# A shared up product in the low-rank stage, a shared sum behind the copies, and two score products ahead of the values

## The chip, the cores and the metric

The kernel runs on one core of a Trainium2 chip. Five engines take part, each with its own queue of instructions that it works off in order: TensorE (PE, matrix products; its weight loads are shown as PEld), VectorE (DVE), ScalarE (ACT), GpSimd (POOL) and SyncE (SP, which issues most DMAs). They wait for each other through semaphores. The metric is the time of one execution in microseconds (us), lower is better. The kernel before takes 1089.24 us, the median of three runs (1088.88 to 1089.26).

## The reference

A network of two layers over 8 sequences of 256 tokens with 256 channels. Each layer has an attention-like part and a feed-forward part, each wrapped as `x = x + layernorm(part(layernorm(x)))`:

```python
x = x + _layernorm(_L0_attn_ref(_layernorm(x), ...))  # state-space mixer, then a gated feed-forward of width 1024
x = x + _layernorm(_L0_ffn_ref(_layernorm(x), ...))   # x @ W.T plus low-rank experts
x = x + _layernorm(_L1_attn_ref(_layernorm(x), ...))  # causal attention, 16 heads of 16
x = x + _layernorm(_L1_ffn_ref(_layernorm(x), ...))   # 64 routed experts, 4 per token, plus 2 shared ones
```

The parts that the change touches:

```python
# _L0_ffn_ref: the low-rank stage
out = x_flat @ W.T
probs = softmax(x_flat @ gate_w.T)                  # 8 experts, the best 2 are kept, weights times 16
h = einsum('th,erh->etr', x_flat, A)
lora = einsum('etr,eor->to', h * wmat.T[:, :, None], B)
return out + lora
# _L1_attn_ref: attention
q, k, v = split_heads(x @ Wq + bq), split_heads(x @ Wk + bk), split_heads(x @ Wv + bv)
attn = softmax(where(causal, q @ k.T / 4, -inf))
return (attn @ v) @ Wo + bo
# _L1_ffn_ref, its shared experts
sg, su = einsum('nd,sfd->nsf', flat, sh_gate_w), einsum('nd,sfd->nsf', flat, sh_up_w)
out = out + einsum('nsf,sdf->nd', silu(sg) * su, sh_down_w)
```

All arithmetic that matters here is in 32-bit floats.

## The kernel before, in words

**Rounds.** The 2048 tokens go through in four rounds of 512 (r = 0 to 3). A round runs the mixer, its feed-forward part (G gate and U up products of width 1024 in 8 pieces, F the down product), the low-rank stage and the attention. The routed and shared experts of a round are not worked in that round: their small pieces are spread as filling over the next round (so all of it happens in r = 1 to 3 for the round before), and those of the last round, with the routed experts, follow in a tail.

**Order.** Nothing schedules the work but the text: each engine has a block in which its instructions are written in the order in which it takes them. `BankPlan` holds, for each of the eight PSUM banks of 512 columns, the list of products that will use it in turn; `plan.before(key)` is the wait of a product for the bank's earlier user to be read out ("drained"), `plan.full(key)` the wait of a reader.

**Shared experts.** `shared_hidden(g, j, d)` (product at L1088) makes for one half g of the 512 hidden columns and one half j of the 512 tokens the gate product SG and the up product SU, four matrix products of 128x256 each. There are four such pieces, in the order of `SHARED = [(0, 0), (1, 0), (0, 1), (1, 1)]`; one stands ahead of the feed-forward part and three between its G and U products (`ffn_steps`). ACT puts silu(SG) into `sg` (two buffers, by turns), DVE multiplies it by SU (`shared_gate`, L1966) into `shared`. `shared_down` (L1103) multiplies by the down weights in the low-rank stage: the first tile of half 0 ahead of that stage's second half, its second tile and half 1 behind the low-rank additions. ACT copies the results to `tmp` (`shared_sum`, L1566), from where a DMA stores them. Half 1 of `shared_down` waits until both SU pieces of half 1 have been multiplied.

**Low-rank stage.** For each half j of the tokens: PE transposes (L982), ACT copies the result to `uT` (L1541), PE multiplies by the weights, gate and A in one product (L1320), ACT copies the gate logits to `lg0` (L1682), DVE picks two experts (from L2271 on) and scales the A products into `hw`. Then for each half PE turns `hw` (L1328), ACT copies it to `hwT` (L1692) and PE adds the B product to the bank (L1332). Before the first half PE makes the product "table" for the routing (`add_to_table`, L1125, bank 7), which DVE adds to its sums in `add_rows` (L2058).

**Norms.** DVE has no power instruction that it uses here: it writes the variance (`ask`, L2079), POOL raises it to -1/2 (L1752), and DVE waits for that (`answered`). After `answered` in the low-rank stage come the sums of L2119 and L2307.

**Attention.** The 16 pairs of heads go through a loop over n. `scores(n, k)` makes the score products S of pair n (masks at L1388, products at L1402 and L1405) and with a lag of five the turned scores ST of pair n - 5 (L1413, L1416). DVE takes row maxima of S (`maxima`, L2376). After four pairs PE turns the maxima (`turn_maxima`, L1426, into the bank NM) and DVE adds them to the queries (`keep_maxima`, L2386); ST of these pairs waits for that. `values(j)` makes the values of half j (L1372), which DVE moves to `v_pad` (`keep_values`, L2336). `fillers` places the four query and key products of the second half (L1348). Pair n uses the banks 4 and 5 (n = 0, 2), 2 and 3 (odd n) or 6 and 7 (even n from 4 on); the values of half 1 use bank 6.

## Time and profile before

| | |
|---|---|
| median of the runs | 1089.24 us (1088.88 to 1089.26) |
| the profiled execution: its time, its span | 1088.81 us, 1087.1 us |
| PE busy | 1003.4 us, 92% of the span |
| DVE, ACT, POOL busy | 783.4, 548.1, 393.3 us |
| granted TensorE clock, mean | 0.988 of full speed |

The page gives busy times over the whole span. The span is that from the first to the last instruction; the execution's time is 1.7 us longer. A 32-bit matrix product stands in the trace as two PE records, so the four products of one SU are eight records. A row of the timeline gives the start, the time until the last record of the row has ended, the engine, the line, and in square brackets how long the engine had been idle and what released it. The three rounds r = 1 to 3 repeat each other at a distance of 243 us; the rows below are from r = 1 unless a start says otherwise.

### The profile page before, as it was taken

The numbers are of one execution on the slowest core, as the hardware profiler recorded it, in microseconds if no ns is written. First come the engines' busy times: TensorE is split into PE (matmuls) and PEld (weight loads), VectorE is DVE, ScalarE is ACT, GpSimd is POOL, SyncE is SP. The second block draws the span as 40 slices with busy tenths as digits, with TensorE's granted clock in tenths as the row PEclk, the third lists the DMA queues.
The fourth block names the chain that finished last, engine by engine and source line by source line (L and its number), as shares of the span: only waits on it lengthen the run. The fifth ranks groups of instructions, "written<-read, shape, count | busy, mean of one in ns | idle before, by whom it ended". The sixth has DMA issues, their size and how long they took to land.

```text
span 1087.1 us, 22200 instructions
## 1 busy us (share of the span) xinstructions
PE 1003.4 (92%) x8288; PEld 612.8 (56%) x8288; DVE 783.4 (72%) x1763; ACT 548.1 (50%) x1178; POOL 393.3 (36%) x605
## 2 busy tenths in 40 slices
PE   6999899889999999989999999989999999899776
PEld 3455546654545666654555666655455666657542
DVE  4889725778889755778889756779888636677425
ACT  3888620346888321446888321446888311531302
POOL 3476301132676011132666011132766101131752
PEclk9999999999999999999999999999999999999978
DMA  6899500003445000003444000004445804005667
GB/s 222 291 293 316 157 1 20 1 2 101 146 140 143 2 1 20 20 2 111 137 147 136 1 1 20 20 2 126 132 137 168 180 1 117 20 2 155 190 216 290
DMA packets 74746, 113.84 MB, mean 105 GB/s; under 512 B 6167, under 2 KB 64542, under 8 KB 73744
## 3 DMA queue, kind: packets, MB, share of 16 engines
q1 hardware_dynamic: 71952, 104.63, 31.6%
q0 software_dynamic: 1536, 3.60, 1.1%
q10 hardware_dynamic: 1152, 4.19, 1.0%
q8 instruction: 66, 1.08, 0.4%
q14 instruction: 40, 0.33, 0.1%
HBM read 93.60 MB, written 19.40 MB: 104 GB/s over the span
## 4 chain that ended last, share of the span: by engine, by line
PE 64%; DVE 14%; ACT 8%; issue 7%; POOL 4%; DMA 2%; SPq 1%; DVEq 0%; POOLq 0%; ACTq 0%
PE bank L991 25%; PE bank L1088 5%; PE bank L1181 4%; PE bank L1300 3%; DVE hf L1926 3%; PE bank L1198 2%; PE bank L1103 2%; PE bank L1004 2%; DMA x<-cum_dram 2%; PE bank L1348 2%; PE bank L1402 2%; PE bank L1405 1%; DVE nmax L2376 1%; POOL rs L1752 1%; PE bank L1360 1%
## 5 line engine op out<-in xcount | busy, mean ns | idle before, releaser
L991 PE MATMUL bank<-uT,w_in 128*128 128x512 f32 (+1 forms) x584 | 272.9, 607 | 3.9 <-DVE hf L1940 3.3
L1926 DVE SCALAR_TENSOR_TENSOR hf<-bank,conv_w,hf 128x510 f32<-128x510 f32 (+2 forms) x224 | 162.5, 744 | 34.4 <-ACT nmax L1599 20.1
L991 PEld LDWEIGHTS bank<-uT,w_in 128*128 128x128 f32 (+1 forms) x584 | 102.7, 188 | 124.0 <-issue 92.4
L1752 POOL TENSOR_TENSOR rs<-ve,half 128x2 f32<-128x2 f32 x56 | 38.9, 695 | 273.4 <-DVE ve L2079 273.2
L1582 ACT ACTIVATE hf<-bank,conv_b,conv_w 128x512 f32<-128x512 f32 x128 | 99.2, 775 | 51.3 <-PE bank L991 50.9
L991 PE MATMUL bank<-uT,w_gu 128*128 128x512 f32 x224 | 98.5, 594 | 0.0
L1181 PEld LDWEIGHTS bank<-hf 64*64 64x64 f32 x2048 | 74.1, 133 | 36.9 <-issue 31.5
L1181 PE MATMUL bank<-hf 64*64 64x128 f32 (+3 forms) x2048 | 88.2, 304 | 7.3 <-POOL hf L1815 3.2
L1560 ACT ACTIVATE xc<-bank 128x512 f32<-128x512 f32 x44 | 26.3, 597 | 104.1 <-PE bank L991 77.0
L2376 DVE TENSOR_REDUCE nmax<-bank 128x2 f32<-128x256 f32 (+1 forms) x128 | 65.0, 553 | 17.7 <-PE bank L1405 15.8
L991 PEld LDWEIGHTS bank<-uT,w_gu 128*128 128x128 f32 x224 | 42.5, 191 | 47.7 <-issue 47.2
L1815 POOL TENSOR_TENSOR hf<-hf,yg 128x506 f32<-128x506 f32 x52 | 65.8, 1266 | 2.4 <-issue 2.4
L1798 POOL TENSOR_TENSOR x<-x,late_keys 128x256 f32<-128x256 f32 x64 | 46.5, 748 | 48.3 <-DMA x<-cum_dram 48.3
L2195 DVE TENSOR_TENSOR turned_p<-dec,bank 128x768 f32<-128x768 f32 x64 | 58.6, 947 | 4.4 <-ACT dec L1639 3.6
L1940 DVE SCALAR_TENSOR_TENSOR hf<-bank,conv_w,hf 128x508 f32<-128x508 f32 x80 | 59.7, 747 | 2.8
L1088 PE MATMUL bank<-uT_moe,w_sgu 128*128 128x256 f32 x256 | 57.7, 380 | 0.0
L1300 PE MATMUL bank<-w_dn,hf 128*128 128x256 f32 x256 | 55.9, 379 | 0.0
L1541 ACT ACTIVATE uT<-bank 128x256 f32<-128x256 f32 x24 | 7.9, 381 | 92.4 <-PE bank L982 92.4
L1088 PEld LDWEIGHTS bank<-uT_moe,w_sgu 128*128 128x128 f32 x256 | 48.6, 191 | 10.2 <-issue 4.3
L1300 PEld LDWEIGHTS bank<-w_dn,hf 128*128 128x128 f32 x256 | 48.8, 190 | 8.2 <-issue 1.9
L2222 DVE TENSOR_TENSOR hf<-xc,bank 128x512 f32<-128x512 f32 x32 | 22.0, 687 | 39.9 <-PE bank L991 35.3
L1824 POOL TENSOR_SCALAR_AFFINE_SELECT turned_p<-turned_p 128x256 f32<-128x256 f32 x48 | 19.5, 429 | 82.0 <-ACT turned_p L1720 82.0
(356 smaller groups left out, 2161.1 us busy)
## 6 DMA issues: line engine op xcount, KB each, us to landing
hf<-cum_dram SPq DMA_DIRECT2D x32, 384.0 KB, 3.5
dec<-cum_dram SPq DMA_DIRECT2D x32, 384.0 KB, 3.9
tmp<-cum_dram SPq DMA_DIRECT2D x32, 384.0 KB, 3.6
x<-cum_dram SPq DMA_DIRECT2D x32, 384.0 KB, 4.0
y_dram<-xf SPq DMA_DIRECT2D x16, 512.0 KB, 6.2
w_in<-in_w_in SPq DMA_DIRECT2D x1, 3584.0 KB, 11.5
w_in<-in_w_egu SPq DMA_DIRECT2D x6, 512.0 KB, 10.6
w_in<-y_dram ACTq DMA_DIRECT2D x5, 512.0 KB, 9.4
```

The costliest lines, as they stand in the source:

```text
L991: mm = pe.matmul(plan[key][0:n, :], w[:, k, cols], uT[:, k, :], start=k == 0, stop=k == DC - 1)
L1088: mm = pe.matmul(plan.of(key, d)[:, i * HALF:(i + 1) * HALF], w_sgu[:, k, o + i * P:o + (i + 1) * P], uT_moe[:, k, j * HALF:(j + 1) * HALF ...
L1181: return pe.matmul(cb[keys, e, first:(SEQ, TRI)[j // 2]], B[:, o + j * KEYS:o + (j + 1) * KEYS], C[:, o + j * KEYS:o + SEQ], start=True, s ...
L1300: mm = pe.matmul(plan[("F", j)][:, i * D:(i + 1) * D], hf[:, f, t * P:(t + 1) * P], w_dn[:, f, :], start=f == 0, stop=f == FF // P - 1)
L1582: act.activation(dst, plan[key][:, :], ACT.Identity, bias=conv_b[:, j:j + 1], scale=conv_w[:, j, TAPS - 1:TAPS]).then_inc(tap0.sem, 1)
L1752: pool.tensor_tensor(rs[:, cols], ve[:, cols], half[:, cols], ALU.pow).then_inc(rstd_ready.sem, 1)
L1798: pool.tensor_tensor(diagonal, diagonal, late_keys[:, :].unsqueeze(1).broadcast_to([P, 2, P]), ALU.add).then_inc(masked.sem, 1)
L1815: pool.tensor_tensor(x, x, last_product, ALU.add).then_inc(conv_sum.sem, 1)
L1926: ins = dve.scalar_tensor_tensor(d, x, conv_w[:, j, TAPS - 1 - s:TAPS - s], d, ALU.mult, ALU.add)
L1940: dve.scalar_tensor_tensor(d, x, conv_w[:, j, TAPS - 1 - s:TAPS - s], d, ALU.mult, ALU.add)\
L2195: dve.tensor_tensor(sc[g % 4], dec[:, d:d + 2, :], both_cb[g % 2][:, :, 0:TRI], ALU.mult).then_inc(plan.drains(("CB", p, b)), 1)
L2376: ins = dve.tensor_reduce(nmax[:, n // 4 % 2, i, col:col + 33:32], S[:, :, cols], AX.X, ALU.max, negate=True)
```

## The change

Three pieces of code move; no product, copy or sum is added or taken away.

1. In r = 1 to 3 the last shared piece, (1, 1), is split. Its gate product stays in the feed-forward part. Its up product stands in the low-rank stage, between the first half's low-rank products and the first tile of `shared_down`. On bank 7 it now comes behind "table". DVE multiplies it (`shared_gate`) in the wait for POOL of the first low-rank half, and `add_rows` stands in the wait for POOL of the second feed-forward half.
2. In r = 1 to 3 ACT's `shared_sum(0)` stands behind the copies of the second half's `hwT` instead of ahead of them.
3. In all four rounds `values(1)` and DVE's `keep_values(1)` stand behind the scores and maxima of pair 3 instead of pair 1, the filler ("Q", 0, 1) goes from n = 4 to n = 3, and `turn_maxima(0)` stands ahead of the scores of pair 4 instead of behind them.

```diff
@@ BankPlan
                 for n, gj in enumerate(SHARED[1:]):
                     plan.use(("SG", gj), 6, r - 1)
+                    if gj == SHARED[3]:
+                        plan.use("table", 7, r - 1)
                     plan.use(("SU", gj), 7, r - 1)
                     if n == 0:
                         plan.use("pos", 6, r - 1)
-                plan.use("table", 7, r - 1)
@@ PE
+            def shared_up(g, j, d):
+                shared_hidden(g, j, d, ("SU",))
+
-            def shared_hidden(g, j, d):
+            def shared_hidden(g, j, d, names=("SG", "SU")):
 
                 for name, o in (("SG", 2 * g * P), ("SU", SHF + 2 * g * P)):
+                    if name not in names:
+                        continue
...
-                        shared_hidden(*f, r - 1)
+                        shared_hidden(*f, r - 1, ("SG", "SU") if f != SHARED[3] else ("SG",))
...
                             if k == DC - 1:
                                 mm.then_inc(plan.fills(("L", t)), 1)
+                    if r > 0 and j == 0:
+                        shared_up(1, 1, r - 1)
...
-                fillers = {4: ("Q", 0, 1), 5: ("K", 0, 1), 6: ("Q", 1, 1), 7: ("K", 1, 1)}
+                fillers = {3: ("Q", 0, 1), 5: ("K", 0, 1), 6: ("Q", 1, 1), 7: ("K", 1, 1)}
...
+                    if n == 4:
+                        turn_maxima(0)
                     scores(n if n < APAIRS else None, n - LAG if LAG <= n < APAIRS + LAG else None)
-                    if n >= 4 and n % 4 == 0 and n <= APAIRS:
+                    if n > 4 and n % 4 == 0 and n <= APAIRS:
                         turn_maxima(n // 4 - 1)
...
-                    if n == 1:
+                    if n == 3:
                         pe.wait_ge(*plan.drained(("T", "att", 1), r))
                         values(1)
@@ ACT
-                        if r > 0:
-                            shared_sum(0, r - 1)
                     for t in (2 * j, 2 * j + 1):
                         act.wait_ge(*plan.full(("LT", t), r))
                         act.activation(hwT[:, t * P:(t + 1) * P], plan[("LT", t)][:, 0:P],
                                        ACT.Copy).then_inc(plan.drains(("LT", t)), 1)
+                if r > 0:
+                    shared_sum(0, r - 1)
@@ DVE
-                    if gk == "SG":
+                    if gk == "SG" and f == SHARED[3]:
+                        late_gate = i % 2
+                    elif gk == "SG":
                         shared_gate(*f, i % 2, r - 1)
...
-                    inv_std(mv[:, H[j], 1], H[j])
+                    ask(mv[:, H[j], 1], H[j])
+                    if r > 0 and j == 1:
+                        add_rows(r - 1)
+                    answered()
                     add_scaled(j, tiles(h1, H[j]), xin).then_inc(x_free.sem, 1)
...
-                if r > 0:
-                    add_rows(r - 1)
...
                 ask(mv[:, H[0], 1], H[0])
+                if r > 0:
+                    shared_gate(*SHARED[3], late_gate, r - 1)
                 low_rank_sum(0)
...
-                    if n == 1:
+                    if n == 3:
                         keep_values(1)
```

The order of PE's instructions at the start of the low-rank stage, before (F down product, table, transposes of half 0, low-rank products, first tile of `shared_down`, transposes of half 1, low-rank products):

```order
L1300 MATMUL bank_3<-w_dn,hf 128x256 x32
L1125 MATMUL bank_7<-oh_rows,yg 128x48 x16
L982 MATMUL bank_5<-ident,u 128x128 x4
L1320 MATMUL bank<-w_lora,uT 128x392 x4
L1103 MATMUL bank_7<-w_sdn,dec 128x256 x4
L982 MATMUL bank_5<-ident,u 128x128 x4
L1320 MATMUL bank_3<-w_lora,uT 128x392 x4
```

and the same place of the changed kernel, whose line numbers are some lines higher:

```order
L1306 MATMUL bank_3<-w_dn,hf 128x256 x32
L1131 MATMUL bank_7<-oh_rows,yg 128x48 x16
L983 MATMUL bank_5<-ident,u 128x128 x4
L1326 MATMUL bank<-w_lora,uT 128x392 x4
L1094 MATMUL bank_7<-uT_moe,w_sgu 128x256 x4
L1109 MATMUL bank_7<-w_sdn,dec 128x256 x4
L983 MATMUL bank_5<-ident,u 128x128 x4
L1326 MATMUL bank_3<-w_lora,uT 128x392 x4
```

The four products of the shared up piece (L1094) stand ahead of `shared_down` and so ahead of the transposes of half 1.

DVE's order in the second half of the feed-forward part's end, before (L2079 is the question to POOL, L2119 the first instruction behind its answer, L2058 the sum `add_rows`):

```order
L2079 TENSOR_SCALAR ve<-mv 128x2
L2119 SCALAR_TENSOR_TENSOR x<-h,rs,xin 128x256 x2
L2124 TENSOR_TENSOR shift<-mv,rs 128x2
L2090 BN_STATS stats<-x 128x6 x2
L2096 BN_AGGR mv<-stats 128x2 x2
L2079 TENSOR_SCALAR ve<-mv 128x2
L2111 TENSOR_SCALAR u<-x,mv,rs 128x256 x2
L2058 TENSOR_TENSOR table<-table,bank_7 128x48
L2271 MAX mx<-lg 128x8 x2
```

and of the changed kernel:

```order
L2089 TENSOR_SCALAR ve<-mv 128x2
L2068 TENSOR_TENSOR table<-table,bank_7 128x48
L2129 SCALAR_TENSOR_TENSOR x<-h,rs,xin 128x256 x2
L2134 TENSOR_TENSOR shift<-mv,rs 128x2
L2100 BN_STATS stats<-x 128x6 x2
L2106 BN_AGGR mv<-stats 128x2 x2
L2089 TENSOR_SCALAR ve<-mv 128x2
L2121 TENSOR_SCALAR u<-x,mv,rs 128x256 x2
L2284 MAX mx<-lg 128x8 x2
```

The sum that frees bank 7 has gone from behind the norm into the first wait for POOL. In the same way L1976 of the changed kernel (the multiplication of the late up product) stands between the question L2089 and the sum L2320 of the first low-rank half.

PE's order in the attention, from the second pair's scores on, before (L1372 values of half 1, L1388 to L1405 scores, L1426 turned maxima, L1348 filler):

```order
L1372 MATMUL bank_7<-w_att,uT 128x256 x4
L1388 MATMUL bank_5<-mask_keys,mask_rows 128x2x32 x8
L1402 MATMUL bank_5<-yg,hf 128x128 x2
L1405 MATMUL bank_5<-yg,hf 128x256 x2
L1388 MATMUL bank_3<-mask_keys,mask_rows 128x2x32 x8
L1402 MATMUL bank_3<-yg,hf 128x128 x2
L1405 MATMUL bank_3<-yg,hf 128x256 x2
L1388 MATMUL bank_7<-mask_keys,mask_rows 128x2x32 x8
L1402 MATMUL bank_7<-sz,hf 128x128 x2
L1405 MATMUL bank_7<-sz,hf 128x256 x2
L1426 MATMUL bank<-ident,nmax 128x128 x2
L1348 MATMUL bank<-uT,w_att 128x256 x2
```

and of the changed kernel:

```order
L1396 MATMUL bank_5<-mask_keys,mask_rows 128x2x32 x8
L1410 MATMUL bank_5<-yg,hf 128x128 x2
L1413 MATMUL bank_5<-yg,hf 128x256 x2
L1396 MATMUL bank_3<-mask_keys,mask_rows 128x2x32 x8
L1410 MATMUL bank_3<-yg,hf 128x128 x2
L1413 MATMUL bank_3<-yg,hf 128x256 x2
L1380 MATMUL bank_7<-w_att,uT 128x256 x4
L1356 MATMUL bank<-uT,w_att 128x256 x2
L1434 MATMUL bank<-ident,nmax 128x128 x2
L1396 MATMUL bank_7<-mask_keys,mask_rows 128x2x32 x8
L1410 MATMUL bank_7<-sz,hf 128x128 x2
L1413 MATMUL bank_7<-sz,hf 128x256 x2
```

The values have gone behind the scores of pairs 2 and 3, and the filler and the turned maxima ahead of the scores of pair 4. POOL's and SP's orders are the same in both kernels.

## Rows read from the trace of the kernel before

**Rows 1.** The page, its first and fourth part.

```profile
PE 1003.4 (92%) x8288; PEld 612.8 (56%) x8288; DVE 783.4 (72%) x1763; ACT 548.1 (50%) x1178; POOL 393.3 (36%) x605
...
PE 64%; DVE 14%; ACT 8%; issue 7%; POOL 4%; DMA 2%; SPq 1%; DVEq 0%; POOLq 0%; ACTq 0%
```

**Rows 2.** Stretches: length, busy PE, PEld, DVE, ACT, POOL, clock, DMA.

```profile
361.80:405.00 43.20, 42.80 (x153) 26.95 (x152) 28.38 (x71) 12.39 (x26) 5.49 (x8) 1.00 0.00 1
...
447.00:455.00 8.00, 6.95 (x99) 4.97 (x101) 5.84 (x14) 1.10 (x3) 0.00 (x0) 1.00 0.01 2
```

**Rows 3.** The chain of waits in the feed-forward part: start, length, work.

```profile
398.32 3.45 PE bank L1088 x16
...
405.21 6.92 PE bank L1300 x32
```

**Rows 4.** Timeline of DVE at the end of the feed-forward part.

```profile
412.15 0.69 DVE L2255 TENSOR_TENSOR h<-bank,h 128x512 f32<-128x512 f32 x1 [6.15 <-PE bank L1300]
```

**Rows 5.** Timeline of PE in the low-rank stage, the last row from r = 3.

```profile
418.86 0.56 PE L1125 MATMUL bank<-oh_rows,yg 128*128 128x48 bf16 x16
...
422.89 1.89 PE L1103 MATMUL bank<-w_sdn,dec 128*128 128x256 f32 x8
...
426.00 0.66 PE L982 MATMUL bank<-ident,u 128*128 128x128 f32 x4 [1.22 <-DVE u L2111]
...
911.88 0.65 PE L982 MATMUL bank<-ident,u 128*128 128x128 f32 x4 [1.21 <-DVE u L2111]
```

**Rows 6.** Timeline of DVE in the second feed-forward half's norm.

```profile
421.94 0.88 DVE L2119 SCALAR_TENSOR_TENSOR x<-h,rs,xin 128x256 f32<-128x256 f32 x2 [0.81 <-POOL rs L1752]
...
425.86 0.20 DVE L2058 TENSOR_TENSOR table<-table,bank 128x48 f32<-128x48 f32 x1
...
426.23 0.24 DVE L2271 MAX8 mx<-lg 128x8 f32<-128x8 f32 x2 [0.17 <-DVE table L2058]
```

**Rows 7.** Timeline of DVE, second half's choice of experts.

```profile
430.17 0.24 DVE L2271 MAX8 mx<-lg 128x8 f32<-128x8 f32 x2 [1.24 <-ACT lg L1682]
```

**Rows 8.** Timeline of all engines at the low-rank additions.

```profile
433.18 0.60 ACT L1566 ACTIVATE tmp<-bank 128x512 f32<-128x512 f32 x1 [2.23 <-PE bank L1103]
...
434.00 1.13 PE L1332 MATMUL bank<-w_lb,yg 128*128 128x256 f32 x4 [0.64 <-ACT yg L1692]
...
434.94 0.88 DVE L2307 SCALAR_TENSOR_TENSOR x<-bank,rs,x 128x256 f32<-128x256 f32 x2 [0.81 <-POOL rs L1752]
434.97 3.40 PE L1103 MATMUL bank<-w_sdn,dec 128*128 128x256 f32 x15
...
439.38 0.63 PE L982 MATMUL bank<-ident,u 128*128 128x128 f32 x4 [0.80 <-issue]
```

**Rows 9.** Timelines of DVE and POOL in the feed-forward part.

```profile
382.41 0.68 DVE L1966 TENSOR_TENSOR dec<-xc,bank 128x512 f32<-128x512 f32 x1
...
382.67 1.77 POOL L1775 TENSOR_TENSOR oh_rows<-in_group,row_parts 128x256 bf16<-128x256 f32 x3 [17.63 <-DVE in_group L2021]
```

**Rows 10.** Timeline of PE and DVE at the start of the attention.

```profile
447.19 0.29 PE L1388 MATMUL bank<-mask_keys,mask_rows 32*128 32x64 bf16 x8
...
448.14 2.00 PE L1372 MATMUL bank<-w_att,uT 128*128 128x256 f32 x8
448.27 1.02 DVE L2376 TENSOR_REDUCE nmax<-bank 128x2 f32<-128x256 f32 x2 [0.52 <-PE bank L1405]
...
450.18 0.76 DVE L2336 TENSOR_TENSOR v_pad<-bank,att_rows 128x256 f32<-128x256 f32 x2 [0.89 <-PE bank L1372]
...
453.15 0.44 PE L1426 MATMUL bank<-ident,nmax 128*128 128x128 f32 x2 [1.05 <-DVE nmax L2376]
...
453.43 1.03 PE L1348 MATMUL bank<-uT,w_att 128*128 128x256 f32 x4
453.63 0.88 DVE L2386 SCALAR_TENSOR_TENSOR hf<-bank,parity,hf 128x256 f32<-128x256 f32 x2 [0.53 <-PE bank L1426]
...
454.57 0.48 PE L1413 MATMUL bank<-hf,sz 32*128 32x256 f32 x2
```

## The prediction, made before the result was known

> **What bounds the kernel now.** I read the page first: PE is busy 92% of the span, and 64% of the chain that ended last is PE's [rows 1]. That is a mean, so I went to the stages by stretches of the timeline. In the feed-forward part PE is busy 42.80 of 43.20 us and DVE 28.38; at the start of the attention PE is busy 6.95 of 8.00 and DVE 5.84 [rows 2]. So the first stage is bound by PE, and there a product that goes away is worth its whole length; in the second PE and DVE wait for each other, and only the order of the waits decides. The chain of waits confirms the first: the last shared piece, gate and up product, stands on it with 3.45 us, directly followed in PE's stream by the last G and U products and the down product [rows 3]. In the low-rank stage the timeline tells another story: PE has made the first tile of the shared down product and then stands still for 1.22 us until DVE has normed half 1 (1.21 in r = 3) [rows 5]. The change fills that hole. It pays if the hole is as long as what is put in.
>
> **Part 1, the up product in the feed-forward part (r = 1 to 3).** Gate and up product are equal: half of 3.45 is 1.73 us that PE no longer spends there [rows 3]. Is another engine late then? DVE loses a multiplication too, and has been idle for 6.15 us when the down product's first half is ready [rows 4]. What follows starts when the down product ends, so all of it comes 1.73 us earlier. Minus 1.73 per round; between 1.7 and 1.8, since the records can be read either way at their ends.
>
> **Part 1, the same product in the low-rank stage.** It has the shape of the tile of `shared_down`, eight records, 1.73 us when others follow. That tile starts at 422.89; with the up product ahead of it PE is through at 422.89 + 2 x 1.725 = 426.34. The transposes start at 426.00 now, with DVE's norm [rows 5]. So the hole takes 1.38 of the 1.73, and the transposes come 0.34 later. Is that on the path? Behind them stand ACT's copies, the low-rank products, ACT's copies of the logits, and DVE has been waiting 1.24 us for these [rows 7]: yes, plus 0.34 per round. Its bounds are 0 (the norm does not move) and 0.67 (both tiles counted with their tail, 2 x 1.89 - 3.11).
>
> The up product needs bank 7 drained of "table". Table's sixteen short products end at 419.42 [rows 5]. `add_rows` now sits in the wait that ends at 421.94 and lasted 0.81, so it starts at about 421.13; from its start to the next instruction of DVE it took 0.37 [rows 6]. It is done at 421.50, inside the wait and 1.39 us before PE asks (422.89). Cost nothing; behind PE's wait there would stand `shared_down` and the transposes, and every microsecond beyond 422.89 would cost one. That DVE is 0.37 earlier at its choice of experts is worth nothing, for it waits for ACT's logits afterwards [rows 7].
>
> DVE's late multiplication takes 0.68 [rows 9] and sits in the wait before L2307, 0.81 long [rows 8]: from 434.13 to 434.81, hidden with 0.13 to spare. `shared_down` of half 1 must wait for it: 434.81 + 0.34 + some 0.05 is 435.20. Its sixteen records last 3.45, as in [rows 3], and end at 438.65; the transposes that follow need DVE's next norm, 439.38 + 0.34 [rows 8]. A spare microsecond covers that. Without the cover (if POOL's power and the multiplication could not run side by side) it would cost 0.68 per round.
>
> One rule bears on that. The trace has this very multiplication beside POOL: it starts at 382.41, POOL's L1775 at 382.67, and it takes 0.68 [rows 9]; what POOL lost, the row doesn't tell. The Trainium skill (SBUF — State Buffer, Who interferes with whom) says that a DVE instruction with two operands from SBUF shuts out a GpSimd instruction that reads SBUF, and that one with at most one does not. The multiplication reads one operand from SBUF and one from PSUM. By the rule the 0.68 is nothing, by the trace alone it stays a bound. I take nothing.
>
> **Part 2, the sum behind the copies.** ACT's sum took 0.60 from 433.18, and PE waited 0.64 for the copies behind it before the second low-rank addition [rows 8]. With the sum behind, PE gets there at most 0.6 earlier. But what ends last is DVE's chain of norms: PE stands 0.80 before the transposes at 439.38 [rows 8]. Worth 0; the sum itself is hidden too, for the next thing that ACT is given is the copy of those transposes. If DVE did not end last, the 0.6 would be a gain.
>
> **Part 3, the attention's start (all four rounds).** Now: values of half 1 at 448.14, DVE moves them at 450.18 and only then takes the maxima of pairs 2 and 3; PE waits 1.05 for these, turns them at 453.15, DVE adds them at 453.63, and the first turned scores start at 454.57 [rows 10]. After: maxima of pair 1 end at 448.27 + 1.02 = 449.29. They free the banks of pair 3, whose scores start 0.06 later (the step from DVE's 454.51 to PE's 454.57) at 449.35 and take 0.95 (447.19 to 448.14). Values at 450.30. Eight records are 1.73, the filler's four 0.86: maxima turned from 452.89, DVE's addition 0.48 later at 453.37 (DVE is free: it gets the values 2.04 after their start, at 452.34, and needs 0.76, until 453.10). 453.37 + 0.88 + 0.06 = 454.31 against 454.57: 0.26 earlier. The scores of pair 4 wait for the values to be moved: 453.16 + 0.95 = 454.11, not last. Behind 454.57 come the fillers and the same loop, so the 0.26 is kept: 4 x 0.26 = 1.04 us. The bounds are wide for such a small term: minus 1.05 per round, if PE's whole wait at 453.15 goes, and plus 0.96, if the maxima came to be turned behind the scores of pair 4 (454.11 + 0.48 + 0.88 + 0.06 = 455.53).
>
> **The sum.** Three rounds of -1.73 + 0.34 are -4.17; with -1.04 it is -5.2 us. The profiled execution took 1088.81 (span 1087.1 and 1.7 around it), so 1083.6; the median of the runs is 0.43 above the profiled one: **1084.0 us**.
>
> **Rivals.**
> - *Given back in the low-rank stage.* The up product delays the transposes by the 0.67 of its upper bound and the late multiplication adds its 0.68 to DVE's chain: 3 x (-1.73 + 1.35) = -1.1, and nothing from the attention: 1088.1. For it: both holes are only just as long as what is put in (1.38 for 1.73, 0.81 for 0.68). Against: DVE's row beside POOL was not longer. 8%.
> - *The attention pays.* Pair 4 now waits for the values, and its scores become the last wait: 4 x 0.96 - 4.17 = -0.3: 1088.9. Against: the order puts the turned maxima ahead. 4%.
> - *Slower: bank 7.* If the up product stood in PE's queue until a sum at the old place of `add_rows` (425.86 + 0.20), it would run from about 426.10, `shared_down` behind it, and the transposes start at 426.10 + 3.45 = 429.55 instead of 426.00: 3 x (3.55 - 1.73) = +5.5, with -1.04 gives 1093.7. It decides from the point where `add_rows` ends later than 422.89; the round turns to a loss 1.39 later, at 424.28. Against: the order has it in the first wait, where 421.50 comes out. 3%.
> - *The clock.* The granted clock was 1.00, the upper level of 2.4 GHz, in the attention's start although PE stood still for 1.05 us there [rows 2, 10]. At 1.2 GHz the PE work between 449.35 and 454.31 (two scores 0.95, values 1.73, filler 0.86, turn 0.28) would last 4.8 us longer, four times, +19: 1103. 1%. The Trainium skill (TensorE: Matmul & The Clock Gate, A second HAM failure mode: psum-queue depth-cycling) speaks against the change here: short pauses between groups of products can make the clock swing. The reordered start has a pause of some 0.3 before pair 3 (448.14 + 0.95 = 449.09 to 449.35) in place of the 1.05, which the clock stood through, so the trace gives the rule little weight.
> - *More from the attention.* The whole 1.05 goes in each round: -4.2 - 4.2: 1080.9. 5%.
>
> **How the numbers follow.** The forecast gets the remaining 79%; with its own small errors it spans 1082.5 to 1086.5. No change is what lies within 0.2%, about what a measurement of this kernel can tell: 1087.06 to 1091.42. Faster is forecast and last rival, 84%; same the first two, 12%; slower bank 7 and the clock, 4%. The range of 8 in 10 takes the lower bounds of the unknown terms on one side and reaches to the edge of the first rival on the other: 1081.8 to 1087.2.
>
> **What would show it.** Right: the last shared rows in the feed-forward part with eight records instead of sixteen; from the up product's start to the transposes of half 1 some 3.45 us without an idle PE; the idle time before L2119 and L2307 of DVE gone into the sum and the multiplication with the starts unmoved; PE idle some 0.2 before `shared_down` of half 1. Turned scores some 0.3 earlier after the transposes of half 1 in the attention. Wrong: an idle PE ahead of the up product with DVE's table as releaser; L2307 later than 0.9 us after the question; PE waiting for `v_pad` with DVE idle; a clock below 1.00 between 361 and 500 us.

## The result, and the profile after

The changed kernel takes 1084.71 us, the median of nine runs (1083.36 to 1087.26), the kernel before on the same chip 1088.66 (1087.86 to 1089.36). The ratio is 0.9966 with a 95% interval of 0.9955 to 0.9976. The prediction was 1084.0 with a range of 1081.8 to 1087.2. The profiled execution took 1084.71 us, its span 1083.0 where it was 1087.1.

The page of the changed kernel, its first and fourth part, to be set against [rows 1]: busy time of the engines, and shares of the chain that ended last.

```profile
PE 1003.7 (93%) x8288; PEld 613.6 (57%) x8288; DVE 783.0 (72%) x1763; ACT 548.5 (51%) x1178; POOL 393.7 (36%) x605
...
PE 69%; DVE 11%; ACT 7%; issue 6%; DMA 3%; POOL 3%; SPq 1%; POOLq 0%; DVEq 0%; ACTq 0%
```

PE has the same 8288 records and the same busy time to 0.3 us. What went is waiting: the share of "issue" and DVE in the chain fell, PE's rose.

The chain of waits of the changed kernel, from the feed-forward part into the low-rank stage (start, length, work), against [rows 3]:

```profile
398.43 1.73 PE bank L1094 x8
...
403.58 13.81 PE bank L1306 x64
...
421.43 1.73 PE bank L1094 x8
423.16 0.86 PE bank L1109 x4
```

Eight records of 1.73 stand where sixteen of 3.45 stood, and the other eight have come to 421.43. Timeline of PE in the low-rank stage, against [rows 5] (in brackets the idle time before, and what ended it):

```profile
417.24 0.56 PE L1131 MATMUL bank<-oh_rows,yg 128*128 128x48 bf16 x16
...
421.27 1.89 PE L1094 MATMUL bank<-uT_moe,w_sgu 128*128 128x256 f32 x8
423.00 1.89 PE L1109 MATMUL bank<-w_sdn,dec 128*128 128x256 f32 x8
424.72 0.60 PE L983 MATMUL bank<-ident,u 128*128 128x128 f32 x4
...
438.04 0.63 PE L983 MATMUL bank<-ident,u 128*128 128x128 f32 x4 [0.81 <-issue]
```

No idle time is left in front of the transposes at 424.72. They start 7.48 us after "table"; before it was 7.14. The up product itself waits for nothing, so bank 7 was free. Timeline of DVE, against [rows 4, 6, 7]:

```profile
410.53 0.69 DVE L2267 TENSOR_TENSOR h<-bank,h 128x512 f32<-128x512 f32 x1 [6.15 <-PE bank L1306]
...
419.35 0.17 DVE L2089 TENSOR_SCALAR ve<-mv 128x2 f32<-128x2 f32 x1
419.42 0.20 DVE L2068 TENSOR_TENSOR table<-table,bank 128x48 f32<-128x48 f32 x1
420.40 0.88 DVE L2129 SCALAR_TENSOR_TENSOR x<-h,rs,xin 128x256 f32<-128x256 f32 x2 [0.78 <-POOL rs L1762]
...
428.83 0.24 DVE L2284 MAX8 mx<-lg 128x8 f32<-128x8 f32 x2 [1.39 <-ACT lg L1692]
```

The sum that frees bank 7 follows the question to POOL at once and has ended 1.65 us before PE asks for the bank (419.62 against 421.27). Its place is not quite free: L2129 starts 1.05 us behind the question (419.35 to 420.40). Before, the question stood at

```profile
420.96 0.17 DVE L2079 TENSOR_SCALAR ve<-mv 128x2 f32<-128x2 f32 x1
```

and L2119 started 0.98 behind it, at 421.94 [rows 6]. So DVE's norm of half 1 comes 0.07 later than before.

Timeline of all engines at the low-rank additions, against [rows 8]:

```profile
432.29 1.13 PE L1340 MATMUL bank<-w_lb,yg 128*128 128x256 f32 x4 [0.26 <-ACT yg L1700]
432.29 0.60 ACT L1576 ACTIVATE tmp<-bank 128x512 f32<-128x512 f32 x1
...
432.62 0.17 DVE L2089 TENSOR_SCALAR ve<-mv 128x2 f32<-128x2 f32 x1
432.70 0.69 DVE L1976 TENSOR_TENSOR dec<-xc,bank 128x512 f32<-128x512 f32 x1
432.87 0.70 POOL L1762 TENSOR_TENSOR rs<-ve,half 128x2 f32<-128x2 f32 x1 [9.23 <-DVE ve L2089]
...
433.60 0.88 DVE L2320 SCALAR_TENSOR_TENSOR x<-bank,rs,x 128x256 f32<-128x256 f32 x2 [0.20 <-POOL rs L1762]
```

The multiplication (L1976) runs beside POOL's power and is through 0.20 us before the answer comes. The start of the attention, PE and DVE, against [rows 10]:

```profile
446.92 1.95 DVE L2391 TENSOR_REDUCE nmax<-bank 128x2 f32<-128x256 f32 x4 [0.52 <-PE bank L1413]
...
448.09 0.29 PE L1396 MATMUL bank<-mask_keys,mask_rows 32*128 32x64 bf16 x8 [0.51 <-DVE nmax L2391]
...
449.05 1.99 PE L1380 MATMUL bank<-w_att,uT 128*128 128x256 f32 x8
...
450.88 1.03 PE L1356 MATMUL bank<-uT,w_att 128*128 128x256 f32 x4
451.08 0.76 DVE L2351 TENSOR_TENSOR v_pad<-bank,att_rows 128x256 f32<-128x256 f32 x2 [0.90 <-PE bank L1380]
451.75 0.38 PE L1434 MATMUL bank<-ident,nmax 128*128 128x128 f32 x2
...
452.17 0.88 DVE L2401 SCALAR_TENSOR_TENSOR hf<-bank,parity,hf 128x256 f32<-128x256 f32 x2 [0.33 <-PE bank L1434]
...
453.11 0.48 PE L1421 MATMUL bank<-hf,sz 32*128 32x256 f32 x2
```

PE's wait of 1.05 ahead of the turned maxima is gone. A wait of 0.51 ahead of pair 3 has come, and the turned scores start at 453.11.

To see where the time went I compare how far equal instructions of the two traces stand apart, stage by stage. The feed-forward part gave 1.72, 1.74 and 1.73 us in its three rounds. The low-rank stage took back 0.28, 0.29 and 0.30, in the last round another 0.17. The attention gave 0.12, 0.12, 0.13 and 0.13. That is -5.19 + 1.04 - 0.50 = -4.65; the span is 4.1 shorter, so some 0.6 us came back in mixers, start and tail, which the change doesn't touch.

### The profile page after: what moved, and what is told of

Same layout as the page of the kernel before. It is cut to its first block, busy times and chain, and to the rows that moved or that the text cites. A ratio compares the mean times of both kernels' runs of the same rounds, so it can differ in the third digit from the quotient of the medians.

```text
span 1083.0 us, 22203 instructions
## 1 busy us (share of the span) xinstructions
PE 1003.7 (93%) x8288; PEld 613.6 (57%) x8288; DVE 783.0 (72%) x1763; ACT 548.5 (51%) x1178; POOL 393.7 (36%) x605
## 4 chain that ended last, share of the span: by engine, by line
PE 69%; DVE 11%; ACT 7%; issue 6%; DMA 3%; POOL 3%; SPq 1%; POOLq 0%; DVEq 0%; ACTq 0%
PE bank L992 26%; PE bank L1094 5%; PE bank L1306 4%; PE bank L1187 4%; PE bank L1109 3%; PE bank L1204 2%; DVE hf L1936 2%; PE bank L1326 2%; PE bank L1005 2%; PE bank L1410 2%; PE bank L1413 2%; PE bank L1356 2%; PE bank L1368 1%; PE bank L1465 1%; PE bank L1380 1%
## 5 line engine op out<-in xcount | busy, mean ns | idle before, releaser
L1094 PE MATMUL bank<-uT_moe,w_sgu 128*128 128x256 f32 x256 | 58.1, 379 | 0.0
L1094 PEld LDWEIGHTS bank<-uT_moe,w_sgu 128*128 128x128 f32 x256 | 48.5, 190 | 11.0 <-issue 4.3
```

The lines of the kernel that those rows point to most:

```text
L1094: mm = pe.matmul(plan.of(key, d)[:, i * HALF:(i + 1) * HALF], w_sgu[:, k, o + i * P:o + (i + 1) * P], uT_moe[:, k, j * HALF:(j + 1) * HALF ...
```

## The experiments

**One part at a time.** Three kernels are the kernel before with one part of the change each. The edit of part2 as an example:

```diff
-                        if r > 0:
-                            shared_sum(0, r - 1)
                     for t in (2 * j, 2 * j + 1):
                         ...
+                if r > 0:
+                    shared_sum(0, r - 1)
```

part1 (the up product):

> The kernel before with part 1 alone (the up product in the low-rank stage, the table's sum and the late multiplication in the waits for POOL). Theory (the up product leaves a stage bound by PE and fills a hole 1.38 us long): 3 x (-1.73 + 0.3) = -4.2 us against before; the transposes of half 1 start 0.3 later after the end of the down product. Rival (parts 2 and 3 carry the gain): no more than -2 us.

part2 (the sum behind the copies):

> The kernel before with part 2 alone (ACT's shared sum behind the copies). Theory (DVE's chain of norms ends last there): 0, within 0.5 us; PE's second low-rank addition starts some 0.4 us earlier, but the transposes behind it at the same time. Rival (the copies are on the path): 3 x -0.4 = -1.2 us.

part3 (the attention's start):

> The kernel before with part 3 alone (scores of pairs 2 and 3 ahead of the values of half 1). Theory from the trace after (turned scores 0.12 us earlier, kept in each of four rounds): -0.5 us. Rival, the forecast's own size: 4 x -0.26 = -1.0 us. Rival (the gain of 4 us comes from here): -3 us or more.

Measured against the kernel before (1089.42 us): part1 1085.65, ratio 0.9967 (0.9953 to 0.9981); part2 1090.48, ratio 1.0009 (0.9998 to 1.002); part3 1088.61, ratio 1.0001 (0.9986 to 1.0016). So part 1 carries the gain. The others are too small for the times, but not for the traces. In part1 the stages moved as in the whole change: -1.73 in the feed-forward part, +0.28, +0.29 and +0.31 in the low-rank stage with the same further 0.17 in the last round (in that round alone DVE stands still for 0.17 ahead of one search for the experts, FIND_INDEX8, at 912.57 in the changed kernel and at 916.05 in part1; the profile shows nothing that it waits for), 0.00 at the attention's start. In part2 no stage moved by more than 0.02, and PE waits 1.18 us ahead of the transposes of the norm instead of 0.80: what it gains before them it waits longer there. Worth nothing, as predicted. In part3 the turned scores came 0.13, 0.12, 0.13 and 0.12 earlier: 0.5 us in all, as expected from the trace after and half of the 1.04 of the prediction. That part2's profile was all the same 1.5 us longer than that of before, in mixers that no edit touched, shows what one execution's remainder is worth.

**rows_back: the sum back at its old place.** This is the rival of bank 7.

```diff
                     ask(mv[:, H[j], 1], H[j])
-                    if r > 0 and j == 1:
-                        add_rows(r - 1)
                     answered()
...
                     norm(tiles(x1, H[j]), u, H[j]).then_inc(u_ready.sem, 1)
+                if r > 0:
+                    add_rows(r - 1)
```

> The changed kernel with add_rows back at its old place behind the norm of half 1. Theory (the up product waits for bank 7, and all behind it in PE's queue with it): in each of three rounds the transposes of half 1 start some 3.2 us later than in the changed kernel: +9.5 us against it, +5.5 against before. Rival (PE has room there, the wait is hidden): less than +2 us against the changed kernel.

Measured: 1100.49 us, ratio 1.0098 (1.008 to 1.0115), by the ratio 10.7 above the kernel before and twice the expected loss. PE's timeline shows the mechanism:

```profile
426.10 2.74 PE L1094 MATMUL bank<-uT_moe,w_sgu 128*128 128x256 f32 x8 [3.06 <-DVE table L2068]
428.64 2.87 PE L1109 MATMUL bank<-w_sdn,dec 128*128 128x256 f32 x8
431.35 0.60 PE L983 MATMUL bank<-ident,u 128*128 128x128 f32 x4
```

The up product starts 7.26 us behind "table" (418.84 in this trace), where the rival had it 7.24 behind (426.10 against 418.86). That the bare times agree to the hundredth is luck: this execution had lost 2.0 us by the end of its first mixer, with a fall of the clock at 123 us, about what the feed-forward part and the attention had then gained. But the two products last 5.25 us and not 3.45. Stretches of the same kernel (busy PE, PEld, DVE, ACT, POOL, then the granted clock):

```profile
424.00:426.00 2.00, 0.00 (x0) 0.00 (x0) 1.15 (x6) 0.00 (x0) 0.70 (x1) 1.00 0.81 255
426.00:428.00 2.00, 1.90 (x7) 1.62 (x8) 1.09 (x10) 0.00 (x0) 0.00 (x0) 0.80 0.01 3
428.00:430.00 2.00, 2.00 (x6) 1.56 (x6) 0.00 (x0) 0.00 (x0) 0.00 (x0) 0.50 0.01 4
430.00:432.00 2.00, 1.95 (x10) 1.47 (x8) 0.00 (x0) 0.24 (x1) 0.00 (x0) 0.85 0.00 0
```

After a wait of 3.06 us the granted clock fell to 0.50, the lower level of 1.2 GHz, in the middle of the work that the wait had held up. It did so in all three rounds. The stage ended 5.3, 5.3 and 5.1 us later than before: 3.55 from the wait, by the rival's sum, and some 1.75 (in the last round 1.5) that the rival did not have and that comes with the fall of the clock. Over the three rounds that is 15.7; less three times 1.73 and the 0.5 of the attention it is 10.0, near the measured 10.7. So the moved sum is a condition of the change: without it the change is a loss.

**gate_out: the late multiplication behind POOL's answer.** It takes away the cover of the multiplication.

```diff
                 ask(mv[:, H[0], 1], H[0])
+                answered()
                 if r > 0:
                     shared_gate(*SHARED[3], late_gate, r - 1)
```

> The changed kernel with DVE's late multiplication behind POOL's answer instead of in the wait for it. Theory (DVE's chain of norms sets the end of the stage, and the wait for POOL hid all of the 0.69): the sum behind it and the attention's first transposes 0.7 us later in each of three rounds, +2.1 us against the changed kernel. Rival (DVE has slack there, PE's shared_down ends last): less than +0.5.

Measured in one series with after_again: 1085.89 us, ratio 0.997 (0.9951 to 0.999). The timeline of DVE, POOL and PE:

```profile
435.25 0.70 POOL L1762 TENSOR_TENSOR rs<-ve,half 128x2 f32<-128x2 f32 x1 [9.23 <-DVE ve L2089]
435.98 0.69 DVE L1976 TENSOR_TENSOR dec<-xc,bank 128x512 f32<-128x512 f32 x1 [0.81 <-POOL rs L1762]
436.59 0.87 DVE L2320 SCALAR_TENSOR_TENSOR x<-bank,rs,x 128x256 f32<-128x256 f32 x2
```

POOL's power takes 0.70 whether the multiplication runs beside it (432.87 in the changed kernel) or not (here). L2320 starts 1.59 after the question (435.00) instead of 0.98, and the attention's first products come 0.59, 0.60 and 0.62 later per round. So the cover is worth 0.6 us per round and the multiplication in it was free. The rule that the prediction quoted (the Trainium skill, SBUF — State Buffer, Who interferes with whom: a DVE instruction with one operand from SBUF does not shut GpSimd out) agrees with these two rows of 0.70.

**after_again: the changed kernel once more.**

> The changed kernel once more, as the measure for the kernels of this call: -4 us against before.

Measured: 1084.18 us, ratio 0.9951 (0.9932 to 0.9969), the kernel before in this series 1088.62. The gain is borne out. Its profiled execution is one of the long ones (1087.32), and that turned out to be useful; it comes back in the last section.

**half: the up product cut in two.** `shared_up` is given the tiles that it is to make: the first stays where the change has the product, the second goes behind the low-rank products of half 1 (the lines of `shared_hidden` that take the tiles are left out here).

```diff
-                    if r > 0 and j == 0:
-                        shared_up(1, 1, r - 1)
+                    if r > 0:
+                        shared_up(1, 1, r - 1, (j,))
```

> The changed kernel with the up product cut in two: two of its four products in the hole ahead of the transposes of half 1, the other two behind the low-rank products of half 1. Theory (the hole is 1.38 long and the product too long by 0.3): the transposes of half 1 go back to DVE's norm, 0.3 earlier per round, and the second pair hides behind DVE's choice of experts: -0.9 us against the changed kernel. Rival (the second pair pushes the turned hw and the additions, and these are on the path): +0.5 per round, +1.6 us.

Measured: 1084.83 us, ratio 0.9947 (0.9925 to 0.9968): no different from after_again by its time. PE's timeline:

```profile
422.96 1.03 PE L1095 MATMUL bank<-uT_moe,w_sgu 128*128 128x256 f32 x4
423.82 1.89 PE L1111 MATMUL bank<-w_sdn,dec 128*128 128x256 f32 x8
426.15 0.66 PE L983 MATMUL bank<-ident,u 128*128 128x128 f32 x4 [0.44 <-DVE u L2123]
```

Now PE waits 0.44 for DVE again, so the transposes start as soon as the norm lets them. They came 0.26 to 0.28 earlier than in the changed kernel, the low-rank products behind them 0.21 to 0.22. So of the 0.34 some 0.27 is the part of the product that didn't fit into the hole. The other 0.07 stays with the halved product too: it is DVE's norm, which comes that much later since `add_rows` stands in its wait (from the question to L2131 it is 1.05 here too, and 0.98 again in rows_back, where the sum is at its old place). The second pair of products pushes the low-rank additions by 0.65, and they are not on the path, against the rival. At the attention's start the lead was 0.16, 0.16 and 0.24, which makes 0.56 us where the theory had 0.9.

**best: half, and the filler behind the turned maxima.**

```diff
-                fillers = {3: ("Q", 0, 1), 5: ...
+                fillers = {5: ...
...
                     if n == 4:
                         turn_maxima(0)
+                        queries_or_keys("Q", 0, 1)
```

> The kernel with the halved up product and, in the attention, the filler behind the turned maxima instead of ahead of them. Theory (the turned maxima stand on the path, the filler does not): turned scores some 0.1 us earlier in each of four rounds beside the 0.9 of the halves: -1.3 us against the changed kernel, -5.3 against before. Rival (DVE's moving of the values ends last, and the filler delays the scores of pair 4): +0.1 per round in the attention, -0.5 in all.

Measured: 1081.21 us (1080.59 to 1086.09), ratio 0.9926 (0.99 to 0.9951); in a second series:

> The kernel best once more (up product cut in two, the filler behind the turned maxima), to bear out its time: 1081.2 us median before (1080.6 to 1086.1), ratio to the kernel before 0.9926. Expected 1081 to 1083, ratio 0.993 to 0.995. If its attention's start keeps PE's wait of 0.5 us ahead of pair 3 and the theory of the clock is right, one round in five or six has a dip to 0.50 there and costs 1.7 us; its runs then stand in two groups 1.7 apart.

1082.68 us, ratio 0.9932 (0.9911 to 0.9953). PE's timeline in best:

```profile
449.58 0.38 PE L1436 MATMUL bank<-ident,nmax 128*128 128x128 f32 x2
449.80 1.03 PE L1358 MATMUL bank<-uT,w_att 128*128 128x256 f32 x4
...
451.63 0.38 PE L1423 MATMUL bank<-hf,sz 32*128 32x256 f32 x2
```

The maxima are turned right behind the values, and the filler runs while DVE adds them. From the transposes of half 1 in the attention to the turned scores it is 0.18 to 0.19 faster than the changed kernel in each of the four rounds, where 0.1 was expected. By its median it is the fastest kernel of the case, in both series. Its stages account for some 1.3 us of the 3 us to after_again in the same series; the rest of that difference is not explained, and the intervals of the two overlap. The runs of best_again stand at 1081.0 and 1081.2, 1082.6 to 1082.8, and 1085.9, and its profiled one (1082.78) has one fall of the clock to 0.50 at the attention's start: that fits the expectation, but six runs are few.

**half_oldatt and fill_hole: the order at the attention's start.** half_oldatt is half without part 3. fill_hole is half with the filler ahead of the scores of pair 3, where PE waits 0.51 us:

```diff
-                fillers = {3: ("Q", 0, 1), 5: ...
+                fillers = {2: ("Q", 0, 1), 5: ...
...
+                    if n == 2:
+                        pe.wait_ge(*plan.drained(("T", "att", 1), r))
                     if n == 3:
-                        pe.wait_ge(*plan.drained(("T", "att", 1), r))
                         values(1)
```

> The changed kernel with the up product cut in two (as in the kernel half) and the attention in its old order (values of half 1 behind pair 1, filler at n = 4, turned maxima behind the scores of pair 4). By the offsets read so far it should be 0.12 us per round slower than half in the attention and equal elsewhere: an undisturbed run at 1083.8 (half 1083.3). Theory of the clock: the granted clock fell to 0.50 at the attention's start in 5 of 28 profiled rounds of kernels with the new order and in none of 12 with the old one, 1.7 us each; if the new order does it, this kernel shows none there in its four rounds, and its runs reach less high than those of half (1082.1 to 1088.9): median 1084.0, none above 1086 for this cause. Rival: the dips fall anywhere and the new order has no part in them: then this kernel's runs spread as half's do, and a dip may stand at its attention's start.

> The changed kernel with the up product cut in two and the filler (Q of chunk 0, half 1) ahead of the scores of pair 3 instead of behind the values, so that PE's wait of 0.51 us between the scores of pairs 2 and 3 is filled with a product of 0.86 us. Expected: the scores of pair 3 start 0.35 later, the values too; the filler is gone from behind them, so the maxima are turned 0.5 earlier, but then PE has nothing but the scores of pair 4 until DVE has moved the values, and the turned scores come with the fifth pair's: between 0.5 us per round earlier and 0.4 later than in half. Theory of the clock: without the wait the granted clock stays at 1.00 at the attention's start in all four rounds. Rival: a dip stands there all the same.

Measured: half_oldatt 1084.01 us (1082.15 to 1085.25), ratio 0.9944 (0.9925 to 0.9963); fill_hole 1083.23 us (1082.21 to 1085.55), ratio 0.9938 (0.9919 to 0.9957). By the times they can't be told from half. Neither has a fall of the clock at the attention's start, and no run of half_oldatt is above 1086, as the theory of the clock had it; but these are four rounds and six runs each. By the traces half_oldatt's turned scores come 0.12 later than half's in both of the rounds where half had the clock at 1.00: the third reading of part 3's worth. In fill_hole they come 0.20 later than in half; PE's timeline shows why:

```profile
447.19 1.13 PE L1358 MATMUL bank<-uT,w_att 128*128 128x256 f32 x4
448.25 0.29 PE L1398 MATMUL bank<-mask_keys,mask_rows 32*128 32x64 bf16 x8
...
452.14 0.29 PE L1398 MATMUL bank<-mask_keys,mask_rows 32*128 32x64 bf16 x8 [0.72 <-DVE v_pad L2354]
```

The wait ahead of pair 3 is filled, and the work that filled it is missing behind the values, where PE now waits 0.72 for DVE to move them.

## Why the prediction held, step by step

*The feed-forward part* (-1.73 per round): measured -1.72 to -1.74. PE was busy 42.80 of 43.20 us there, so a product that left was worth its whole length.

*The low-rank stage* (+0.34): the transposes start 7.48 instead of 7.14 after "table", which is the 0.34 to the hundredth; one step on, at the low-rank products, 0.29 is left, for the transposes took 0.60 where they had taken 0.66 behind the wait. half shows that 0.27 of it is the misfit between hole and product. The other 0.07 is a term that the prediction had at nothing: the sum in the wait makes DVE's norm that much later, and it did not show because PE's two products ended later still.

*Bank 7 and the late multiplication at nothing*: right but for these 0.07, and each is shown by the kernel that takes its cover away (rows_back, gate_out). One sign of being wrong was set too tight: the prediction named "L2307 later than 0.9 us after the question", but that step was 0.98 before the change (433.96 to 434.94) and is 0.98 behind it (432.62 to 433.60). Without the first cover the change is a loss of 11 us, without the second it gives 1.8 us less by the stages, 1.7 by the medians. The rival of bank 7 was priced 3.55 per round; it measured 5.1 to 5.3, because I had let PE's work go on at the upper level of the clock behind the wait.

*Part 2 at nothing*: right; PE's wait before the second addition went from 0.64 to 0.26, and the transposes of the norm behind it still wait (0.81 at 438.04; in part2 that wait took up the whole lead).

*The attention* (-0.26): right in its mechanism, wrong in its size: -0.12 to -0.13 in the changed kernel, in part3, and in half against half_oldatt, so -0.50 in all for the -1.04. I laid my chain of steps, moved by the lead of 1.34 at that place, against the trace: pair 3 came 0.08 later than I had put it, since the step from DVE's maxima to PE took 0.15 and not 0.06 (447.94 to 448.09; of the four reductions from 446.92 on the first two end 1.02 later, as long as two took in [rows 10]); the filler came 1.83 behind the values and not 1.73, another 0.10; DVE's addition followed the turned maxima by 0.42 instead of 0.48. With 0.01 at the turned maxima that is 0.08 + 0.10 + 0.01 - 0.06 = 0.13 of the 0.26. The step of 0.06 was that from DVE's additions to PE. The trace of before has one from DVE's maxima to PE as well:

```profile
451.15 1.95 DVE L2376 TENSOR_REDUCE nmax<-bank 128x2 f32<-128x256 f32 x4 [0.22 <-PE bank L1405]
```

These maxima end at 453.10, and PE turns them from 453.15 on [rows 10], 0.05 later. So a row of the same two engines would not have given the 0.15 either; what makes it longer behind the second of four reductions is not shown. Such a sum of steps errs by its small terms: here by 0.13, as much as the gain itself came to.

*The sum*: -5.2 predicted, -4.65 by the stages. With the 0.6 that came back elsewhere the profiled execution lost 4.1, and the medians differ by 3.95. That 1084.71 lies as close as 0.7 to the forecast of 1084.0 is in part luck: the gain was 1.25 short, but the kernel before took 1088.66 in this series and not the 1089.24 from which the forecast was made.

*The clock* was given 1% as a rival that strikes in every round. It fell in some rounds of some executions, at 1.7 us each, which the prediction had not thought of; whether the change has a part in that is open, and the last section has the numbers.

## What to carry to other kernels

Look for a stretch where PE stands still for another engine and one where it never does: a product moved from the second into the first is worth what fits into the hole, and the misfit is paid nearly in full (here 0.28 of 0.34 at the end of the stage). A moved product brings its bank's waits with it, so move the instruction that frees the bank into a wait of its own engine first; that decided here between -4 and +11 us. A short reordering that only shifts which engine waits is worth tenths, less than one fall of the clock takes in a single run; its worth can be read from the stages of a trace, where the times of twelve runs could not show it here (part3: ratio 1.0001).

## What the runs showed of the hardware

**Single drops of the granted clock.** The nine runs of the changed kernel lie in two groups, five at 1083.4 to 1084.7 and four at 1086.1 to 1087.3. The profile shown above is of the first group; that of after_again (1087.32) is as long as the second. The values of half 1 in the first round, in the timeline of PE in after_again:

```profile
206.94 0.29 PE L1396 MATMUL bank<-mask_keys,mask_rows 32*128 32x64 bf16 x8 [0.51 <-DVE nmax L2391]
...
207.90 3.61 PE L1380 MATMUL bank<-w_att,uT 128*128 128x256 f32 x8
```

and in the first profile of the changed kernel:

```profile
207.55 1.99 PE L1380 MATMUL bank<-w_att,uT 128*128 128x256 f32 x8
```

The stretches of after_again at this place (the granted clock is the number behind POOL's):

```profile
207.00:209.00 2.00, 2.00 (x19) 1.50 (x19) 1.72 (x4) 0.00 (x0) 0.00 (x0) 0.78 0.00 0
209.00:211.00 2.00, 2.00 (x6) 1.55 (x6) 0.03 (x1) 0.00 (x0) 0.00 (x0) 0.50 0.00 0
211.00:213.00 2.00, 2.00 (x28) 1.59 (x28) 1.06 (x3) 0.52 (x2) 0.00 (x0) 0.87 0.00 0
```

The same products in the same order, with the same wait of 0.51 before them, ran at 1.2 GHz for some 3.4 us (the three stretches lack 0.22, 0.50 and 0.13 of full speed; at half speed that is 0.88 + 2.00 + 0.52), and the turned scores came 1.68 later. after_again has a second such drop at 692 us, half two (450 and 935), gate_out one (208), best_again one (930): 6 of the 32 profiled rounds of kernels with the new order and the wait of 0.51. None stood at this place in the 16 rounds of kernels with the old order (before, part1, part2, half_oldatt), though PE waits 1.05 there, nor in the four of fill_hole, which has no wait ahead of pair 3. If the six drops fell by chance on any of these 48 rounds of both orders, all six would be among the 32 in 7% of cases, and most of these rounds had been profiled before the question was put. If the new order invites the drop, it costs 6/32 x 1.7 = 0.3 us per round in the mean, more than the 0.12 that part 3 brings; the times of part3 (ratio 1.0001) can't decide this. Single drops also stood elsewhere: at 123 us, ahead of any edit, in rows_back and half, after waits of PE of 1.9 and 2.0 us, and at 477 us in part1, which has the old order, after a wait of 0.68.

Every run has a mean granted clock, profiled or not, and these means give the new order no support as the cause. The mean is 0.986 or less in 13 of 64 runs of the kernel before and in 19 of 92 runs of all kernels with the old order, 21%; of the kernels with the new order and its wait (without rows_back, whose clock falls in three rounds behind its long wait) it is so in 12 of 64, 19%. Long runs are no mark of the new order either: the kernel before has them in all three later series, in that of after_again six of 26 at 1091.0 to 1097.1 with a median of 1088.6. The mean does not tell where in a run the clock fell, and every profile, that of before too, has stretches at 0.50 in the tail from some 1003 us on. So single drops are shown, with their price; that the new order invites them is not shown.

The Trainium skill (TensorE: Matmul & The Clock Gate, A second HAM failure mode: psum-queue depth-cycling) says that frequent short pauses between groups of products can make the clock swing between its levels, and that the loss lies in the swings and not in the products at full clock. The rows agree in that the products at 1.00 are as fast as ever and that these drops come behind a pause; the same pause of 0.51 was followed by a drop in 6 rounds and by none in 26. The prediction gave the rule little weight because the old pause of 1.05 had been harmless. It was harmless in all 16 profiled rounds with it; that alone does not tell what a shorter pause at another place does, and whether the six drops are its doing is open.
